# State space stages: order of first copies, diagonals, roots and first decays, with other PSUM banks and other places for waiting rows

## The edit

It copies the first input projection before the diagonals of the convolution are made, makes four diagonals (those of the fourth block) next and the other twelve after the silu; it computes the decays of the first two scans after two of the four dt blocks; the deviations of the other three sequences in stage A are taken at the second scan, and what VectorE makes of them at the fifth, as stage B has it before. The decays use the bank pairs 4-5, 0-1, 2-3 in place of 0-1, 2-3, 4-5. In stage B the rows of sequences 1 to 3 wait in slices 4 and 5 of sz, xc and dt, and SyncE waits only for the first sequence's sum before it goes on.

```diff
--- before.py
+++ after.py
@@ -205,7 +205,8 @@
     m.shift = al([128, NT], "shift")
     m.shifted = m.count(L + "shift", 1)
     m.scr = k.dram(L + "scr", [B, 32, T])
-    m.a = [k.psum[:, 2 * i:2 * i + 2, :] for i in range(RING_A)]
+
+    m.a = [k.psum[:, 2 * i:2 * i + 2, :] for i in (2, 0, 1)]
     m.y = k.psum[:, 6, :]
     m.work = k.psum[:, 7, :]
     c = m.count
@@ -229,7 +230,7 @@
     m.spilled = c(L + "B_C_spilled", B, 16)
     m.rows = [c(L + f"B_C_rows{i}", 2 * B, 16) for i in range(UNITS)]
     m.decay, m.fed, m.scan, m.out, m.summed = (c(L + s, n) for s in ("decay", "input", "scan", "h_C", "y_summed"))
-    m.diag = c(L + "diagonals", 1)
+    m.diag = c(L + "diagonals", 2)
     m.direct = c(L + "D_x", 4 * B)
     m.gated = c(L + "gated", 4 * B)
     return m
@@ -293,14 +294,15 @@
 
 def mamba_home(m, b):
 
-    return m.row[:, b, 0, :, :].rearrange("p a (t c) -> p (a t) c", c=D)
+    place = m.row[:, 0, 0, :, :] if b == 0 else (m.sz, m.xc, m.dt)[b - 1][:, 4:6, :]
+    return place.rearrange("p a (t c) -> p (a t) c", c=D)
 
 
 def mamba_sp(k, m, sp):
     if m.rnd:
         for b in range(B):
             sp.dma_start(mamba_home(m, b), k.DR["m0res"][T * b:T * b + T, :].rearrange("(t p) c -> p t c", p=128)).then_inc(*m.home_in[b].up)
-        sp.wait_ge(*m.home(B - 1))
+        sp.wait_ge(*m.home(0))
     else:
         mamba_weights_sp(k, m, sp)
     for b in range(B):
@@ -370,6 +372,8 @@
     o = m.xc[:, s % SIX, :]
     if n == 0:
         pool.wait_ge(*m.drawn(mamba_use("in", b, 0)))
+        if m.rnd and b == 1:
+            pool.wait_ge(*m.home(2))
         if s >= SIX:
             pool.wait_ge(*m.direct(s - SIX))
         pool.tensor_scalar(o, m.xs[:, 0, 0:T], cw[:, 0:1], pv(k, L + "cb", 4)[:, 0:1], ALU.mult, ALU.add).then_inc(*m.taps.up)
@@ -456,8 +460,7 @@
         for item in mamba_items(i):
             mamba_item_pe(k, m, pe, *item)
         if g == 0:
-            if s:
-                pe.wait_ge(*m.gated(s - 1))
+            pe.wait_ge(*(m.gated(s - 1) if s else m.diag(1)))
             pe.matmul(m.y, m.dg[:, 12 + s % 4, :], m.xc[:, s % SIX, :], start=True, stop=False).then_inc(*m.direct.up)
         pe.wait_ge(*m.out(i))
         for j in range(2):
@@ -559,28 +562,31 @@
         x_stats_act(k, act, 4 * m.rnd)
     mamba_item_act(k, m, act, "h", 0, 0)
     mamba_item_act(k, m, act, "h", 0, 1)
-    for j in range(12):
-        act.activation(m.dg[:, j, :], k.ident, ACT.Identity, scale=pv(k, L + "cw", 16)[:, 4 + j:5 + j])
+    cw = pv(k, L + "cw", 16)
+    mamba_item_act(k, m, act, "in", 0, 0)
+    for j in range(8, 12):
+        g = act.activation(m.dg[:, j, :], k.ident, ACT.Identity, scale=cw[:, 4 + j:5 + j])
+    g.then_inc(*m.diag.up)
+    for j in range(1, 4):
+        mamba_item_act(k, m, act, "in", 0, j)
+    mamba_silu_act(k, m, act, 0)
+    for j in range(8):
+        act.activation(m.dg[:, j, :], k.ident, ACT.Identity, scale=cw[:, 4 + j:5 + j])
     for j in range(4):
         g = act.activation(m.dg[:, 12 + j, :], k.ident, ACT.Identity, scale=pv(k, L + "D", 4)[:, j:j + 1])
     g.then_inc(*m.diag.up)
-    for j in range(4):
-        mamba_item_act(k, m, act, "in", 0, j)
-    if m.rnd == 0:
-        for j in range(1, B):
-            x_stats_act(k, act, 4 * m.rnd + j)
-        act.activation(m.t0[:, 4:NT], k.xmv[:, 4:NT, 1], ACT.Sqrt).then_inc(*m.dev.up)
-    mamba_silu_act(k, m, act, 0)
     mamba_item_act(k, m, act, "xp", 0, 0)
     mamba_item_act(k, m, act, "dt", 0, 0)
     mamba_soft_act(k, m, act, 0, 0, 0, 1)
-    for j in range(1, 4):
-        mamba_item_act(k, m, act, "dt", 0, j)
-    act.wait_ge(*m.drawn(LEAD - 1))
+    mamba_item_act(k, m, act, "dt", 0, 1)
     act.wait_ge(*m.a_neg(0))
     act.wait_ge(*m.zeros(1))
+    act.wait_ge(*m.drawn(mamba_use("in", 0, 3)))
     mamba_decay_act(k, m, act, 0)
+    act.wait_ge(*m.drawn(mamba_use("dt", 0, 1)))
     mamba_decay_act(k, m, act, 1)
+    for j in range(2, 4):
+        mamba_item_act(k, m, act, "dt", 0, j)
     mamba_soft_act(k, m, act, 0, 1, 1, 4)
     for i in range(PER * B):
         b, n = i // PER, i % PER
@@ -588,9 +594,11 @@
             mamba_decay_act(k, m, act, i + 2)
         for item in mamba_items(i):
             mamba_item_act(k, m, act, *item)
-        if m.rnd and i == 1:
+        if i == 1:
             for j in range(1, B):
                 x_stats_act(k, act, 4 * m.rnd + j)
+            if m.rms:
+                act.activation(m.t0[:, 4:NT], k.xmv[:, 4:NT, 1], ACT.Sqrt).then_inc(*m.dev.up)
         if n == 6 and b:
             x_stats_act(k, act, 4 * (m.rnd + 1) + b - 1)
         if n == (2 if b else 4):
@@ -680,11 +688,6 @@
         for j in range(1, B):
             dve.wait_ge(*k.x_in[j](0))
             x_stats_dve(k, dve, j)
-        for j in range(1, B):
-            x_inverse_dve(k, dve, j)
-            dve.wait_ge(*k.inv_dev(j))
-        mamba_rms_dve(k, m, dve, 1, slice(4, NT))
-        mamba_shift_dve(k, m, dve)
     for ob in range(3):
         mamba_conv_dve(k, m, dve, ob)
     if m.rnd:
@@ -704,10 +707,12 @@
         dve.tensor_tensor_scan(flat, flat, m.bu[i % 3][:, :, :].rearrange("p a n -> p (a n)"), 0.0, ALU.mult, ALU.add).then_inc(*m.scan.up)
         if g == 0 and s:
             mamba_gate_dve(k, m, dve, s - 1)
-        if m.rnd and i == 4:
+        if i == 4:
             for j in range(1, B):
                 x_inverse_dve(k, dve, 4 * m.rnd + j)
             dve.wait_ge(*k.inv_dev(4 * m.rnd + B - 1))
+            if m.rms:
+                mamba_rms_dve(k, m, dve, 1, slice(4, NT))
             mamba_shift_dve(k, m, dve)
         dve.wait_ge(*m.scan(i))
         if i >= RING_C:
```

## What the kernel has to compute

```python
xz = h @ in_proj_w.T                     # h: x, normalised by rows (layer 0: RMS norm)
x, z = split(xz)                         # 512 channels each
xc = silu(conv_b + sum(xpad[:, k:k + L, :] * conv_w[:, k] for k in range(4)))
dt, Bm, Cm = split(xc @ x_proj_w.T)      # 16 (layer 1: 1), 16, 16 columns
dt = softplus(dt @ dt_proj_w.T + dt_proj_b)
h_t = exp(dt * A) * h_(t-1) + (dt * xc) * B_t      # 16 states a channel
y = sum over states of h_t * C_t + D * xc
out = (y * silu(z)) @ out_proj_w.T       # added to x
```

## Baseline

| | before |
|---|---|
| time, median of 3 | 2862.91 us |
| the profiled execution's own time | 2874.28 us |
| its span | 2872.5 us |
| PE / DVE / ACT / POOL busy | 85% / 76% / 52% / 32% |
| 0 to 72 us: PE / DVE / ACT busy, granted clock | 40.34 / 35.12 / 41.80 us, 0.81 |
| 72 to 200 us: PE / DVE / ACT busy, granted clock | 112.19 / 120.64 / 86.03 us, 0.99 |
| chain that ended last, shares | PE 45%, DVE 29%, ACT 11%, issue 9% |
| scans (L704), 256 of them | 585.5 us, 2287 ns each |

### Its profile

How to read it: one execution, slowest core, us unless ns; L and a number is a source line. 1 busy time by engine, 2 the same in 40 slices (tenths; PEclk the granted TensorE clock), 3 DMA queues, 4 the chain that set the end, 5 groups by cost and what they waited for, 6 DMA issues and landing times.

```text
span 2872.5 us, 31782 instructions
## 1 busy us (share of the span) xinstructions
PE 2434.7 (85%) x10916; PEld 1581.7 (55%) x10916; DVE 2171.1 (76%) x3206; ACT 1495.2 (52%) x2616; POOL 928.2 (32%) x703
## 2 busy tenths in 40 slices
PE   5989886588998899968995788897679987899997
PEld 2333432366776566747884234333234444799997
DVE  4999999788996365437894999999965553577775
ACT  5666564255665222325885766665314344367762
POOL 2878776200000000010221687777502134100004
PEclk8999999899999799978997999999978786799998
DMA  4031140390000000012431230303074131255642
GB/s 173 1 117 59 60 142 0 127 308 7 24 1 1 35 1 30 8 65 99 144 117 52 118 118 1 118 19 111 0 119 96 34 87 46 89 202 213 215 177 85
DMA packets 99562, 245.33 MB, mean 85 GB/s; under 512 B 9165, under 2 KB 63321, under 8 KB 92234
## 3 DMA queue, kind: packets, MB, share of 16 engines
q1 hardware_dynamic: 86490, 220.46, 23.3%
q0 software_dynamic: 5376, 14.70, 1.5%
q10 hardware_dynamic: 7536, 8.13, 1.1%
HBM read 187.96 MB, written 48.81 MB: 82 GB/s over the span
## 4 chain that ended last, share of the span: by engine, by line
PE 45%; DVE 29%; ACT 11%; issue 9%; POOL 2%; DMA 1%; SPq 1%; ACTq 1%; another core or an unknown queue 0%; POOLq 0%; DVEq 0%
DVE psum L704 10%; PE psum L464 6%; PE psum L109 5%; PE psum L111 4%; PE psum L110 4%; PE psum L116 3%; DVE ch L715 3%; PE psum L427 2%; ACT g L3426 2%; PE psum L1360 2%; PE psum L1330 2%; PE psum L1346 2%; ACT WH L3279 2%; PE psum L2731 2%; PE psum L1308 2%
## 5 line engine op out<-in xcount | busy, mean ns | idle before, releaser
L347 POOL TENSOR_TENSOR bu<-u,row 128x1024 f32<-128x1024 f32 x254 | 597.8, 2359 | 274.4 <-DVE psum L704 173.4
L464 PE MATMUL psum<-ch,ident 128*128 128x512 f32 x1024 | 507.9, 624 | 132.5 <-DVE ch L715 131.9
L704 DVE TENSOR_TENSOR_SCAN psum<-psum,bu 128x1024 f32<-128x1024 f32 x256 | 585.5, 2287 | 16.5 <-ACT psum L548 16.1
L464 PEld LDWEIGHTS psum<-ch,ident 128*128 128x128 f32 x1024 | 186.7, 195 | 420.6 <-DVE ch L715 240.6
L548 ACT ACTIVATE psum<-dt,A 128x511 f32<-128x511 f32 x512 | 332.4, 682 | 0.4
L715 DVE TENSOR_TENSOR ch<-psum,row 128x1024 f32<-128x1024 f32 x256 | 312.9, 1222 | 7.8
L3426 ACT ACTIVATE g<-psum,bias 128x256 f32<-128x256 f32 x248 | 101.0, 471 | 146.8 <-PE psum L111 131.1
L427 PE MATMUL psum<-hT,inw 128*128 128x512 f32 x256 | 136.9, 666 | 37.0 <-ACT sz L506 24.8
L109 PE MATMUL psum<-WH,hs 128*128 128x256 f32 x496 | 146.8, 296 | 10.4 <-DVE hs L3506 6.2
L109 PE MATMUL psum<-xT,WH 128*128 128x256 f32 x496 | 142.0, 286 | 7.6 <-DVE xT L3469 7.6
L110 PE MATMUL psum<-WH,hs 128*128 128x256 f32 x496 | 142.4, 287 | 0.3 <-issue 0.3
(11 more groups left out here) (416 smaller groups left out, 5965.3 us busy)
## 6 DMA issues: line engine op xcount, KB each, us to landing
W<-in_m1W SPq DMA_DIRECT2D x24, 2052.0 KB, 8.7
row<-Ascr SPq DMA_DIRECT2D x64, 512.0 KB, 4.9
row<-Bscr SPq DMA_DIRECT2D x64, 512.0 KB, 4.8
m1buf<-zt SPq DMA_DIRECT2D x8, 2048.0 KB, 16.8
W<-in_m0W SPq DMA_DIRECT2D x16, 1024.0 KB, 7.2
m1res<-ob ACTq DMA_DIRECT2D x23, 256.0 KB, 5.3
m0buf<-zt SPq DMA_DIRECT2D x2, 2064.0 KB, 19.1
xe<-m0buf SPq DMA_DIRECT2D x8, 516.0 KB
```

Source lines behind the costliest of these rows:

```text
L347: e.tensor_tensor(m.bu[i % 3][:, :, :], u, m.row[:, g, 0, :, :], ALU.mult).then_inc(*m.fed.up)
L464: p = pe.matmul(m.y, k.ident, m.ch[i % RING_C][:, j, :], start=False, stop=g == UNITS - 1 and j == 1)
L704: dve.tensor_tensor_scan(flat, flat, m.bu[i % 3][:, :, :].rearrange("p a n -> p (a n)"), 0.0, ALU.mult, ALU.add).then_inc(*m.scan.up)
```

## On the chip

The edit hardly moved the run time (-0.31%).

| | before | changed |
|---|---|---|
| time, median of 7 runs each | 2862.91 us | 2853.96 us |
| ratio to before | | 0.9969, 95% interval 0.9959 to 0.9978 |
| the profiled execution's own time, its span | 2874.28, 2872.5 us | 2855.15, 2853.4 us |
| first, third and ninth scan of stage A start at | 56.68, 64.94, 87.60 us | 44.74, 55.45, 80.50 us |
| last scan of stage A starts at | 531.13 us | 522.09 us |

A forecast was written before the change was run, and what follows sets the result against it. The prediction took the engines' chain of waits to bound both stage openings, and VectorE's scans and products after them. Stage A's terms, 9.7 - 1 - 2 + 1.6, net 8.3 us, stage B 0 to 0.5: 2855 us, range 2850 to 2861.

The forecast's parts named there:

- the convolutions would start near 19.0 us: Stage A opening, VectorE: convolutions start near 19.0 instead of 27.44 us, with the first copy early and the roots moved back.
- the x projection near 29.9: Stage A, TensorE: the x projection starts near 29.9 us, held by the last projection copy and the fourth convolution.
- its result be copied near 33.6, 9.7 us earlier: Stage A: the copy of the x projection's result moves from 43.29 to about 33.6 us, a lead of 9.7 us.
- the x projection itself would take 3.6 instead of 6 us: Stage A, TensorE: the x projection takes stage B's 3.62 us instead of about 6, as TensorE has idled less.
- the lead would reach the third scan unchanged: Stage A: ScalarE is busy without a gap up to the third scan's decays; that scan comes near 55.3 us.
- reordering dt and decays would add nothing: Stage A, ScalarE: reordering dt and decays before the third scan gains nothing more.
- the roots' two table loads would make the fifth scan wait about 1 us: Stage A, ScalarE: roots, table load and load back, some 3.4 us, before the fifth decays cost about 1 us of wait.
- the reciprocals, scale and shift between two scans would cost about 2 us: Stage A, VectorE: these operations, 1.7 us before the change, now lie between scans and cost about 2 us.
- the wait of 1.78 us before the eighth scan would be absorbed: Stage A: the moved operations absorb the wait before the eighth scan, giving 1.6 us back in the sum.
- stage B would gain 0 to 0.5 us: Stage B: rows come 5 us earlier and a 5.23 us wait goes, but the fifth scan hardly moves: 0 to 0.5 us.

## Looking back

### Why the prediction was right

The main cause: in stage A, VectorE's convolutions stood in program order behind reciprocals that had to wait for ScalarE's square roots of three other sequences, so they started at 27.44 us though the first one's data lay ready at 19.7. The change starts them at 19.09. Moving only the roots and their use, with everything else as before, gave a ratio of 0.9976 (0.9958 to 0.9993) and a stage A 9.6 us shorter; putting only them back took the whole gain away (1.0006; stage A again as long as before, within 0.05 us); and moving VectorE's convolutions alone ahead of the reciprocals, with ScalarE's order untouched, gave 0.9964 (0.9948 to 0.9981).

Point by point:

- That the convolutions would start near 19.0 us, the x projection near 29.9, and its result be copied near 33.6, 9.7 us earlier: measured 19.09, 30.12 and 33.80, 9.49 us earlier. Once the convolutions were early, the fourth one on TensorE and the silu held the x projection, as forecast. That the x projection itself would take 3.6 instead of 6 us was right too (3.63 against 6.04): about a quarter of the lead is TensorE's granted clock, 1.00 instead of 0.60. In the kernel before it fell during the wait ahead of the projection (1.00 from 28 to 31 us, 0.50 from 34 to 37.2 us).
- That the lead would reach the third scan unchanged, and that reordering dt and decays would add nothing: forecast near 55.3, measured 55.45; 55.47 with the old order. The first scan came 11.94 us earlier, but the third then waited 3.69 us. From the first dt block (35.65 us in the changed kernel) ScalarE works through the same list without a gap up to the third decays, so what is done first inside the list does not matter.
- That the roots' two table loads would make the fifth scan wait about 1 us: it lost 0.97 us (its wait was 0.90). The ScalarE page of the Trainium skill ("ScalarE: Activation LUTs", What ACT_TABLE_LOAD costs) gives about 1283 ns for a load and about 2.66 us for a switch with its drain. The trace agrees on the load (1.28 us) and shows no more for the switch, and here the measurement decides: a copy ended at 58.59, the load began at 58.61 and the root at 59.90.
- That the reciprocals, scale and shift between two scans would cost about 2 us: this term was mis-sized. It was worked out as if the operations took what they took before (1.7 us in all). The sixth scan starts 6.75 us after the fifth instead of 3.46: 3.29 us. One operation with 12 columns was busy for 2.30 us instead of 0.17. It started at 65.89, 0.08 us after GpSimd began a product of 2.35 us from SBUF (65.81 to 68.16), and ended at 68.19. With only the roots and their use moved the same happened (GpSimd 67.20 to 69.56, VectorE 67.28 to 69.58), and where the operation ran with GpSimd idle it took 0.17 us. The Trainium skill, "SBUF — State Buffer", section SBUF: two separate sides, says that VectorE, with two inputs from SBUF, and GpSimd take a shared pair of ports as an exclusive lock for a whole instruction; the trace agrees for this one, with two tensors from SBUF, which was held until the product ended (the small ones behind it took 0.17 to 0.23 us, but GpSimd was idle by then). Stage B of the kernel before agrees too, and the missed price could have been read there: just after a product of GpSimd began (1618.29 to 1620.64 us) three reciprocals with one input tensor took 0.28 us together, and the 12-column operation with two behind them took 2.04 us and ended at 1620.67.
- That the wait of 1.78 us before the eighth scan would be absorbed (1.6 us back): 1.86 us came back.
- Not foreseen: 2.31 us more came back at the first product with silu(z). Before, ScalarE was late there with the normalised rows of the next sequence, TensorE idled 3.59 us for them, fell to a lower clock (mean 0.76 from 85 to 92 us), and VectorE waited 2.19 us for its sums. With VectorE held up by the moved operations, ScalarE and TensorE caught up. TensorE's clock fell here too, to a mean of 0.66 from 70 to 75 us after 2.65 us of idle time, but VectorE had no wait for its sums there, and from 75 to 92 us it was 1.00. So the moved operations, which cost 3.29 us, were paid back with 4.17 us. With only the roots and their use moved, neither wait was there; with VectorE's convolutions alone ahead of the reciprocals, and so nothing between the scans, both were back (1.78 and 2.58 us).
- The sum: forecast 9.7 - 1 - 2 + 1.6 = 8.3 us; the traces give 9.49 - 0.97 - 3.29 + 1.86 + 2.31 = 9.4 us (each term a difference of starts of scans) at the tenth scan and 9.04 at the end of the stage, the timed runs 8.95 (6.3 to 11.7). That the forecast came so near is in part luck: the two misses, 1.3 us too little cost and 2.3 us of return not seen, point in opposite directions.
- That stage B would gain 0 to 0.5 us although a wait of 5.23 us goes: it gained nothing (514.11 before, 514.18 after, from the first sum of rows to the last scan). With the rows waiting in their old slices again the wait was back and the stage as long (514.06). The x projection is held by the fourth convolution and the fifth scan by ScalarE's unbroken work; the wait for the rows lay in front of a wait that ends later.

### What to carry to other kernels

In a chain of engines, look for operations that stand in program order ahead of the urgent ones and wait for something that is not urgent; moving them can be worth the whole gap (8.09 us of waiting here), and a single reordering on one engine may be enough: VectorE's convolutions moved alone made stage A 7.3 us shorter, the whole change 9.0 us. A lead at the first use is worth only what is left where the next engine's unbroken list ends, so follow it two or three steps before booking it. Small VectorE operations with two tensors in SBUF, put between products of GpSimd, have to be booked at what is left of GpSimd's instruction when they start, here up to 2.30 us for 0.17 us of work.

### What the runs showed of the hardware

- A 12-column tensor_tensor of VectorE took 2.30 us beside a GpSimd product from SBUF, and 0.17 us alone. In stage B of the kernel before, three reciprocals with one input tensor took 0.28 us beside such a product.
- The x projection's eight instructions took 3.63 us after 1.81 us of idle time of TensorE (clock 1.00), 5.33 us after 2.40 us (0.68) and 6.04 us after 9.25 us (0.60). In the second of these profiles a wait longer by 0.6 us came with 1.7 us more.
- The length of the wait alone did not settle the clock: after 2.61 us of idle time, four sums ahead of the 42nd scan of stage A took 1.98 us in one profile (clock 1.00) and 2.66 to 3.13 us in five others. The instructions there are the same in all six; what decided it is not shown.
